# A decoder layer's expert stage: the second PSUM bank of transposed rows is copied by ScalarE instead of VectorE

### What is the reference?

```python
probs = softmax(x @ gate_w.T)                    # 64 experts
topk_w, topk_idx = top_k(probs, 6)
topk_w = topk_w / topk_w.sum()
h = silu(einsum('th,eih->tei', x, experts_w1))   # 256 -> 176
y = einsum('tei,ehi->teh', h, experts_w2)        # 176 -> 256
out = layernorm(x + einsum('teh,te->th', y, combine) + shared_out)
```

### What does the change do?

VectorE copies only the first bank of `ps_ux`; ScalarE copies the second at the head of its round, ahead of its weighting of results. `ux_evac` now gets two increments per round, and its waits count two.

```diff
-PER_TILE = {..., "y_evac": 4, "th_done": 3}
+PER_TILE = {..., "y_evac": 4, "th_done": 3, "ux_evac": 2}
...
+            def ux_second_half(k, u):
+                q = 2 * k + u
+                act.wait_ge(*ev("ux_ready", q))
+                act.wait_ge(*half("h_ready", q - 2, 1))
+                act.activation(uxt[:, 8 * u + 4:8 * u + 8, :], ps_ux[:, 1, :].rearrange("p (c n) -> p c n", c=4), ACT.Copy)\
+                   .then_inc(sem("ux_evac"), 1)
...
-            quads(act, [(5, y_evac), (0, load_rows), (3, silu)], (load_rows,), order, 2, 1 << 16, 6, page_rounds,
-                  [(5, y_evac), (3, silu), (0, load_rows)], {y_evac: y_evac_last})
+            quads(act, [(2, ux_second_half), (5, y_evac), (0, load_rows), (3, silu)], (load_rows,), order, 2, 1 << 16, 6, page_rounds,
+                  [(5, y_evac), (3, silu), (0, load_rows), (2, ux_second_half)], {y_evac: y_evac_last})
...
                 dve.wait_ge(*ev("ux_ready", q))
                 dve.wait_ge(*half("h_ready", q - 2, 1))
-                for b in range(2):
-                    m = dve.tensor_copy(uxt[:, 8 * u + 4 * b:8 * u + 4 * b + 4, :],
-                                        ps_ux[:, b, :].rearrange("p (c n) -> p c n", c=4))
-                m.then_inc(sem("ux_evac"), 1)
+                dve.tensor_copy(uxt[:, 8 * u:8 * u + 4, :], ps_ux[:, 0, :].rearrange("p (c n) -> p c n", c=4))\
+                   .then_inc(sem("ux_evac"), 1)
```

More of the change, by code:

```diff
@@ L67 @@
 PAGE = ("need", "start", "filled", "beyond", "taken", "base", "place", "moved", "kept", "top")
-PER_TILE = {"pt_ready": 2, "pt_evac": 2, "w1_copied": 4, "w2_copied": 4, "h_ready": 2, "gu_ready": 2, "uplace_done": 2, "page_steps": len(PAGE), "y_evac": 4, "th_done": 3}
+PER_TILE = {"pt_ready": 2, "pt_evac": 2, "w1_copied": 4, "w2_copied": 4, "h_ready": 2, "gu_ready": 2, "uplace_done": 2, "page_steps": len(PAGE), "y_evac": 4, "th_done": 3, "ux_evac": 2}
 IM = 128
```

### Where does the old version spend its time?

How to read it: one execution, slowest core, us unless ns; L and a number is a source line. 1 busy time by engine, 2 the same in 40 slices (tenths; PEclk the granted TensorE clock), 3 DMA queues, 4 the chain that set the end, 5 groups by cost and what they waited for, 6 DMA issues and landing times.

```text
span 1013.5 us, 34889 instructions
## 1 busy us (share of the span) xinstructions
PE 961.2 (95%) x9354; PEld 838.2 (83%) x9354; DVE 763.1 (75%) x2699; ACT 492.8 (49%) x1339; POOL 516.3 (51%) x642
## 2 busy tenths in 40 slices
PE   6899999999889999999977899999999999999996
PEld 5789899898779999999966788888888888876785
DVE  6788888888568888888876777777776776764286
ACT  2666666666466666767641233333333333333144
POOL 1122222222127777777772366566656666656483
PEclk9999999999989999999989999999999999998898
DMA  9586676676213333333464677778767777786895
GB/s 273 147 239 197 189 216 193 195 213 186 59 52 123 131 126 126 126 126 121 143 188 125 181 221 218 229 230 251 230 212 223 247 237 223 236 278 227 336 397 194
DMA packets 151848, 199.32 MB, mean 197 GB/s; under 512 B 19709, under 2 KB 122614, under 8 KB 151800
## 3 DMA queue, kind: packets, MB, share of 16 engines
q1 hardware_dynamic: 86312, 107.24, 35.1%
q0 software_dynamic: 20032, 52.14, 13.8%
q10 hardware_dynamic: 45456, 39.37, 13.7%
HBM read 106.45 MB, written 96.40 MB: 200 GB/s over the span
## 4 chain that ended last, share of the span: by engine, by line
PE 85%; DVE 5%; DMA 3%; issue 2%; ACT 2%; ACTq 1%; POOL 0%; DVEq 0%; SPq 0%; POOLq 0%
PE psum L1074 10%; PE psum L1005 9%; PE psum L929 9%; PE psum L1009 6%; PE psum L1068 5%; PE psum L1084 5%; PE psum L703 4%; PE psum L940 4%; PE psum L1033 3%; PE psum L716 3%; PE psum L890 3%; PE psum L762 3%; PE psum L727 3%; PE psum L856 2%; PE psum L691 2%
## 5 line engine op out<-in xcount | busy, mean ns | idle before, releaser
L1491 POOL DMA_INDIRECT expert_results<-arena,udest x224 | 230.5, 1029 | 170.2 <-ACT arena L1385 113.7
L1476 POOL DMA_INDIRECT expert_rows<-row,dest x192 | 185.9, 968 | 93.6 <-issue 83.9
L1385 ACT ACTIVATE arena<-psum,uweight 128x256 f32<-128x256 f32 x220 | 86.4, 475 | 122.1 <-PE psum L1009 117.2
L2087 DVE COPY arena<-arena 128x512 f32 x224 | 84.8, 439 | 40.8 <-issue 37.0
L1074 PE MATMUL psum<-uxt,arena 128*128 128x128 f32 x896 | 114.9, 281 | 0.0
L1074 PEld LDWEIGHTS psum<-uxt,arena 128*128 128x128 f32 x896 | 104.2, 191 | 9.6 <-issue 9.6
L1463 POOL TENSOR_TENSOR attic<-attic,c_bout 128x256 f32<-128x256 f32 x32 | 23.5, 735 | 172.4 <-DVE attic L1580 161.8
L1005 PE MATMUL psum<-arena 128*128 128x256 f32 x448 | 108.6, 385 | 1.8 <-ACT arena L1385 1.8
L929 PE MATMUL psum<-x2t,attic 128*128 128x128 f32 x768 | 99.5, 280 | 0.0
L2071 DVE COPY arena<-arena 128x384 f32 x224 | 78.6, 372 | 27.7 <-issue 13.7
L929 PEld LDWEIGHTS psum<-x2t,attic 128*128 128x128 f32 x768 | 95.0, 195 | 2.2 <-issue 0.4
(11 more groups left out here) (237 smaller groups left out, 2098.8 us busy)
## 6 DMA issues: line engine op xcount, KB each, us to landing
expert_rows<-attic SPq DMA_DIRECT2D x64, 548.0 KB, 5.7
arena<-expert_rows ACTq DMA_DIRECT2D x222, 137.0 KB
arena<-in_w_experts SPq DMA_DIRECT2D x64, 256.0 KB
arena<-expert_results SPq DMA_DIRECT2D x40, 384.0 KB, 5.5
arena<-in_w_experts SPq DMA_DIRECT2D x64, 192.0 KB
attic<-in_x SPq DMA_DIRECT2D x32, 128.0 KB, 2.2
attic<-in_ctx_t SPq DMA_DIRECT2D x32, 128.0 KB, 5.1
arena<-in_ctx SPq DMA_DIRECT2D x32, 128.0 KB, 2.3
```

The source lines that it names most:

```text
L1385: act.activation(uy[:, 4 * u + v, :], ps[v], ACT.Identity, scale=uweight[u][:, v:v + 1])\
L1476: pool.indirect_dma_start(listd, bass.IndirectOffsetOnAxis(ap=dest[u][:, j:j + 1], axis=0), row[u][:], None).then_inc(sem(f"scatter{u}"), 16)
L1491: pool.indirect_dma_start(yd, bass.IndirectOffsetOnAxis(ap=udest[u][:, v:v + 1], axis=0), uy[:, 4 * u + v, :], None, bounds_check=T * K - ...
L2087: dve.tensor_copy(uw[:, 4 * u + v, W1:UW], ring2[:, bass.ds(e & (WS2 - 1), 1), :].rearrange("p a n -> p (a n)"))\
```

### How fast was the old version?

| | before |
|---|---|
| median of 3 executions | 1015.33 us (1012.46 to 1017.18) |
| the profiled execution | 1015.43 us, span 1013.5 us |
| granted TensorE clock, mean | 0.98 |
| PE busy | 961.2 us (95%) |
| DVE busy | 763.1 us (75%) |
| ACT busy | 492.8 us (49%) |
| POOL busy | 516.3 us (51%) |
| chain that ended last | PE 85%, DVE 5%, DMA 3%, issue 2%, ACT 2% |

### What was predicted before the run?

The prediction took TensorE, 95% busy, to bound the expert stage: 1015.3 us less about 1 us gained, nothing added on ScalarE, gave about 1014.5 us, with a range of 1010 to 1019.5 us.

### Did it help?

The kernel now needs 1.8% more time.

| | before | after |
|---|---|---|
| median | 1015.89 us (8 runs, 1012.46 to 1017.19) | 1033.59 us (8 runs, 1031.44 to 1035.80) |
| the profiled execution | 1015.43 us, span 1013.5 us | 1033.12 us, span 1031.3 us |
| granted TensorE clock, mean | 0.98 | 0.975 |

The change made the kernel slower: ratio 1.0176, 95% interval 1.0158 to 1.0194, which is 17.7 us.

What follows compares the result with a forecast made beforehand.

Steps and rivals of the forecast that it cites:

- Bound by TensorE, nothing to win in the loop: Expert stage: TensorE, 95% busy, sets the pace; nearly none of VectorE's 36 us of copies lies on the path.
- 0.5 to 1.5 us: Expert stage: gain from fewer TensorE waits, directly for VectorE's copies and by ScalarE's row loads and silu before up products.
- So nothing is added.: ScalarE in the expert stage: the new copy, about 0.59 us, comes after silu into idle time and adds nothing.
- The other side, 1031 us: ScalarE's chain: copy pushes silu out 0.3 us in each of 54 rounds, adding 16 us; over 0.5% slower given 0.11.
- The 0.2 us between the end of silu and the up products: Expert stage, one round: silu ended at 774.92 us, up products started at 775.14 us; the slack behind the slower case.

### Why was the prediction wrong?

The prediction was 1014.5 us, about no change; measured were 1033.59 us against 1015.89 us.

*The main cause.* In the unrolled opening rounds of the expert stage the changed kernel puts ScalarE's copy of the second bank last in its step, behind silu and four row-load issues (in the first step behind the issues alone), and TensorE's next transposes wait for that copy. Four times TensorE stood idle 4.2 to 4.6 us, 17.64 us in all where the kernel before waited 4.74 us, and its matmuls behind each wait ran slower, by 7.4 us in all. By the seventh of 56 rounds TensorE was 20.1 us behind the kernel before. With the copy put first in the opening rounds, and nothing else changed, the kernel took 1012.74 us (0.999 of before, 0.997 to 1.0011). With the slow order kept and ScalarE copying in the first three rounds only, it took 1031.70 us (1.0167 of before, 1.0128 to 1.0206).

*Bound by TensorE, nothing to win in the loop.* The prediction took 0.5 to 1.5 us for what the copies on VectorE cost TensorE. The runs agree, at its lower end. From the seventh round to the 54th each took 6.67 us in both kernels, but for two rounds before the change, of 6.93 and 6.90 us: 0.5 us in all. Not even these are surely the change's, as the kernel with the copy behind silu and ahead of the row loads, in which ScalarE copies in every round, had one such round too, of 6.89 us. The kernel with only the order mended is equal to before within its interval. The copies taken from VectorE, 36 us of them, were nearly all off the path.

*"So nothing is added."* This step failed: the prediction put the new copy's cost on ScalarE's side at nothing. It said that the copy comes after silu, into ScalarE's idle time, and took that from one round of the loop at 775 us. In the loop it is true: in the round at 772 us after the change, ScalarE stood idle 0.17 us until the transposes were done and then copied. In the opening rounds the copy stands behind silu too, but also behind the issues. The diff showed this in its second list of steps, which is for the opening rounds, and the prediction priced only the first, which is for the loop. The trace of before had the price, in ScalarE's timeline:

```profile
556.44 0.60 ACT L1403 ACTIVATE arena<-psum 128x512 f32<-128x512 f32 x1 [0.69 <-PE psum L1074]
557.83 2.32 ACTq L1378 DMA_DIRECT2D arena<-expert_rows  x4
```

Silu ended at 557.0 us, and the four row-load issues behind it at 560.15 us. A copy that starts 0.1 us behind them and takes 0.6 us, and 0.14 us of signal, would let the transposes start at about 561.0 us, where they started at 557.12 us. That is 3.9 us a round, an estimate of 15 to 16 us for four rounds, before any slower clock; the measured growth of the waits was 12.9 us.

*The other side, 1031 us.* The prediction named it as the strongest way to be slower: silu pushed out by 0.3 us in each of 54 rounds. The time is near by luck, the mechanism is not what happened: no round from the seventh to the 54th took longer after the change. The 0.2 us between the end of silu and the up products, from which that way was priced, belong to the first of the two exceptional rounds, which the prediction took for an exception when it counted the gain and not here; one round earlier, still before the change, silu ended at 766.02 us and the up products started at 767.99 us. A loss of 0.3 us in each round and one of 5 us in each of four give nearly the same total; only the rounds seen one by one tell them apart.

*Which part of the order.* With the copy behind silu but ahead of the row loads in the opening rounds, the kernel took 1013.33 us (0.9993, 0.9971 to 1.0014). So it is the issues, not silu, that cost. VectorE's place signal, for which the issues also wait, held them in the first of the four waits alone: there it came 1.5 us behind the transposes, which were done at 550.6 us. In a later one its last operation ended at 568.6 us, silu started at 571.4 us and the issues at 572.8 us. The Trainium skill, "Perfetto Trace Analysis", section "DMA Instruction — HWDGE (DVE, Sync)", says that the issuing sequencer is free for its next instruction only once the descriptors have been generated and its own increments done. The trace agrees: four issues took 2.0 to 2.3 us of ScalarE's sequencer, and the copy, though its data had long been there, began 0.1 us behind the last.

*The clock.* Windows of 10 us of the kernel after, and then of the kernel before (the columns are busy us of PE, PEld, DVE, ACT and POOL with their instructions, then the granted TensorE clock, the DMA share and GB/s):

```profile
555.00:565.00 10.00, 5.87 (x40) 5.05 (x40) 4.08 (x14) 1.13 (x4) 0.00 (x0) 0.79 0.25 63
...
575.00:585.00 10.00, 8.57 (x56) 6.94 (x56) 3.96 (x14) 2.98 (x7) 2.14 (x2) 0.83 0.32 92
585.00:595.00 10.00, 6.62 (x32) 5.22 (x34) 2.89 (x11) 1.34 (x3) 1.98 (x3) 0.66 0.36 112
595.00:605.00 10.00, 10.00 (x94) 8.80 (x91) 5.65 (x19) 4.88 (x13) 5.99 (x6) 1.00 0.63 176
```

```profile
555.00:565.00 10.00, 8.04 (x69) 7.06 (x67) 6.39 (x23) 1.96 (x4) 0.00 (x0) 1.00 0.55 157
...
585.00:595.00 10.00, 10.00 (x83) 8.11 (x83) 7.53 (x23) 3.63 (x9) 6.57 (x7) 1.00 0.76 239
```

With the waits of 4.2 to 4.6 us the granted clock of a window fell to 0.79, 0.83 and 0.66, a mixture of the two levels, 1.2 and 2.4 GHz. Windows laid over the slow matmuls alone show it unmixed, or nearly so:

```profile
555.30:559.10 3.80, 3.80 (x25) 3.14 (x25) 1.08 (x4) 0.00 (x0) 0.00 (x0) 0.50 0.14 42
565.70:569.30 3.60, 3.56 (x25) 2.93 (x25) 1.08 (x4) 0.00 (x0) 0.00 (x0) 0.54 0.13 40
576.80:580.00 3.20, 3.20 (x9) 2.33 (x8) 2.39 (x9) 0.00 (x0) 0.00 (x0) 0.55 0.02 5
588.40:593.50 5.10, 5.10 (x16) 4.09 (x16) 2.50 (x9) 0.60 (x1) 0.00 (x0) 0.52 0.22 72
```

TensorE was busy all the time there, at the lower level. Around the waits of before, up to 1.47 us, the clock stayed at 1.00 (from 550 to 560, 560 to 570 and 574 to 580 us). The fall did not always come during the wait: from 563.0 to 565.7 us and from 573.0 to 575.6 us, with TensorE idle, the granted clock was 1.00, and the low stretch came with the matmuls behind. The longer matmuls sum to 7.4 us, over a third of the 20.3 us by which waits and matmuls grew in the opening. The Trainium skill, "TensorE: Matmul & The Clock Gate", section "What's actually happening", says that the idle array is held at 1.2 GHz and sustained work releases it to 2.4 GHz; the trace agrees: idle for 4.2 to 4.6 us came ahead of each low stretch, and the clock was back at 1.00 from 595 us on, where TensorE was busy without a gap.

*What stays open.* That the clock alone cost 7.4 us is read from lengths of instructions and from the granted clock over them, and was not isolated by a run. In every run the long waits and the slow matmuls came and went together. What a single late copy costs is not settled either: the kernels with three and with four of them lay equally far above before, within an interval of 13.0 to 20.9 us for three.

### What carries over to other kernels?

A step that is moved to another engine has a place in more than one order: in the loop, and in the unrolled rounds ahead of and behind it. Price it in each, above all where the pipeline is filling and every engine waits for the one before it.

An engine that also issues DMAs is not idle while it issues. A wait of another engine that is put behind a burst of issues (here 2.0 to 2.3 us for four) pays for the whole burst, and on TensorE it may pay again in the clock.

Before believing a loss per round, compare the start of the same step in both traces, round by round: here 20.1 us of lag stood there by the seventh round and did not grow in the next forty-seven. The same look guards against an exceptional round: the one that the prediction was worked out from was one of two slower ones among forty-seven.

### What did the runs show of the hardware?

An issue of a 128-partition row load with its page taken from a register took 0.34 us on ScalarE's sequencer, and about 0.5 us with its register work; in the profile these stretches count as idle ACT (3.20 us of idle before the copy at 565.00 us, put down to "issue"), so that an engine at 51% busy could hold up one at 94%. The Trainium skill, "DMA: Bandwidth & Descriptors", section "Issuing engines are not separate DMA queues", calls the sequencer's time to initiate a DMA usually small beside the DMA. One issue agrees with that here: about 0.5 us, where in the chain of before TensorE got its rows 2.5 and 4.7 us after the last issue had started. Four in a row, 2.0 to 2.3 us, do not: they are near the shorter of these two times, and whatever stands behind them on the engine waits for all four.

With TensorE idle for 4.2 to 4.6 us, four times, the matmuls behind ran at a granted clock of 0.50 to 0.55; the down products among them took 3.33 and 3.47 us, where they took 1.89 us before. Waits of up to 1.47 us left the clock at 1.00.
